# Two routed layers on one core: 128-row products with spreads of the split type in the second layer, and the second layer's preparation placed anew among the first layer's tiles

## The edit

In phase 3 the last chunk's `down_a` and `down` take all 128 rows (the extra rows of weights and of `mh`, `ml` are zero), and the spreads use 128 rows of float32r, the type of the split parts; `sel` is loaded as float32 into a part of `yo` and converted by ScalarE. In group 0 the scalings, sums and gathers of the groups ahead move behind other work. In phase 2 the head's scalings and sums are halved and placed in neighbouring tiles, weight pieces begin at tile 7 and leave out the tiles of the gathers, the last seven stand behind the last tile's gather, the first loads of pieces wait for the first product, one Silu stands ahead of the first tile, `lora_a` moves from tiles 61 and 64 to 71 and 72, and the scaling and sum of group 1's first half from behind the tiles to tiles 71 to 73.

```diff
+    PIECE_AT = [n for n in range(7, NT, 2) if n not in (45, 47, 53, 55)]
+    LOAD_AT = ([n - 6 for n in PIECE_AT] + list(range(66, NT)))[:NQ - PIECES]
...
# phase 2, SyncE
+                sp.wait_ge(gu_done, 1)
                 for q in range(PIECES):
                     load_piece(q)
...
# phase 2, TensorE
-                    if n == 61:
+                    if n == 71:
                         head.lora_a(pe, 0, 0, 0)
-                    if n == 64:
+                    if n == 72:
                         head.lora_a(pe, 0, 0, 1)
...
# phase 2, ScalarE
+                act.wait_ge(hid_zero, 1)
+                nc.scalar.activation(hid[:, 0, 0:1], hid[:, 0, 2 * P - 1:2 * P], ACT.Silu)
...
+                    if n == 41:
+                        head.scale(nc.scalar, 0, 0, (0,))
                     if n == 42:
-                        head.scale(nc.scalar, 0, 0)
+                        head.scale(nc.scalar, 0, 0, (1,))
                     if n == 49:
-                        head.scale(nc.scalar, 0, 1)
+                        head.scale(nc.scalar, 0, 1, (0,))
+                    if n == 50:
+                        head.scale(nc.scalar, 0, 1, (1,))
...
-                head.scale(nc.scalar, 1, 0)
+                    if n == 71:
+                        head.scale(nc.scalar, 1, 0, (0,))
+                    if n == 72:
+                        head.scale(nc.scalar, 1, 0, (1,))
+                        head.split_ua_hi(nc.scalar, 0, 0)
+                head.split_ua_hi(nc.scalar, 0, 1)
...
# phase 2, VectorE
-                    if n == 43:
-                        head.combine(V, 0, 0)
-                    if n == 50:
-                        head.combine(V, 0, 1)
+                    if n in (43, 44):
+                        head.combine(V, 0, 0, (n - 43,))
+                    if n in (51, 52):
+                        head.combine(V, 0, 1, (n - 51,))
...
+                    if n in (72, 73):
+                        head.combine(V, 1, 0, (n - 72,))
-                head.combine(V, 1, 0)
...
# phase 2, GpSimd
-                    if n % 2 == 1:
-                        split_piece(n // 2)
+                    if n in PIECE_AT:
+                        split_piece(PIECE_AT.index(n))
...
+                for q in range(len(PIECE_AT), NQ):
+                    split_piece(q)
                 head.tiles_stored(pool, 2 * (G // P) * E)
                 head.gather(nc.gpsimd, 1, 0, 0)
...
# phase 3
-        cT = m.sb("cT", [NC1, G], BF16)
-        sel = m.sb("sel", [NC1, N_SEL1 * P], BF16)
+        cT = m.sb("cT", [P, G], F32R)
+        sel = m.sb("sel", [P, N_SEL1 * P], F32R)
+        sel_f = yo[:, 1:SUB, :].rearrange("p b d -> p (b d)")[:, 0:N_SEL1 * P]
...
-                    part = (ch[r(c), c % 2, :], cl[r(c), c % 2, :]) if i == 0 else (mh[r(c), c, :], ml[r(c), c, :])
+                    part = (ch[:, c % 2, :], cl[:, c % 2, :]) if i == 0 else (mh[:, c, :], ml[:, c, :])
...
-                        last = mm3(pe, out(b), (tokens(mh[r(c), c, :], b), tokens(ml[r(c), c, :], b)),
-                                   w(W1_BLK + c * BLK1 + 2 * D + 3 * P, D, c), c == 0 and b % 2 == 0, False)
+                        last = mm3(pe, out(b), (tokens(mh[:, c, :], b), tokens(ml[:, c, :], b)),
+                                   w(W1_BLK + c * BLK1 + 2 * D + 3 * P, D), c == 0 and b % 2 == 0, False)
...
# phase 3, ScalarE, one body
-                    if not prev:
-                        head.scale(nc.scalar, g, 1)
                     split_c(t, 0)
                     silu(t, 0, 1)
                     split_c(t, 1)
-                    if ahead:
+                    if not prev:
+                        head.scale(nc.scalar, g, 1)
+                    elif ahead:
                         head.scale(nc.scalar, t + 2, 0)
                     silu(t, 1, 1)
...
                     split_mix(t, 2)
+                    if not prev:
+                        head.scale(nc.scalar, t + 2, 0)
...
+                act.wait_ge(sel_in, 16)
+                nc.scalar.copy(sel[:, :], sel_f).then_inc(sel_made, 1)
                 over_groups_ahead(act, body)
...
# phase 3, VectorE, one body
-                    if not prev:
-                        head.combine(V, g, 1)
                     hidden(t, 1, 1)
                     mix(t, 0)
                     weigh(t, 1, 1, q)
                     mix(t, 1)
+                    if not prev:
+                        head.combine(V, g, 1)
...
-                    if ahead:
+                    if ahead and prev:
                         head.combine(V, t + 2, 0)
...
                     hidden(t, 3, 1)
+                    if not prev:
+                        head.combine(V, t + 2, 0)
...
+                for part in (cT[:, :], mh[HALF:P, C1 - 1, :], ml[HALF:P, C1 - 1, :]):
+                    V.memset(part.bitcast(F32), 0.0).then_inc(rest_zero, 1)
```

More of the change, by code:

```diff
@@ L969, in lora_a, with scale @@
         last.then_inc(self.ua_done, 1)
[L973 to L976, removed]
+    def scale(self, act, g, h, rows=(0, 1)):
+        for b in rows:
+            reach_then(act, self.y_in[b], 16 * (4 * g + 2 * h + 2), self.passed("act"))
+        for b in rows:
             for k in range(2):
@@ L981, in scale @@
                 last = act.activation(self.yg[:, b, k, :], self.yg[:, b, k, :], ACT.Copy, scale=share)
-        last.then_inc(self.scaled, 1)
+        if rows[-1] == 1:
+            last.then_inc(self.scaled, 1)
     def split_x_hi(self, act, g):
@@ L1028, in make_mask, with combine @@
                           ALU.mult).then_inc(self.mask_made, 1)
[L1030 to L1033, removed]
+    def combine(self, dve, g, h, slots=(0, 1)):
+        if slots[0] == 0:
+            if h == 0:
+                dve.wait_ge(self.rows_in, 16 * (g + 1))
+            dve.wait_ge(self.scaled, GATHER_HALVES * g + h + 1)
         half = slice(2 * h, 2 * h + 2)
-        for k in range(2):
+        for k in slots:
             if k:
@@ L1095, in phase_2 @@
     HEAD_PIECES = -(-W1_BLK // P1W)
+    PIECE_AT = [n for n in range(7, NT, 2) if n not in (45, 47, 53, 55)]
+    LOAD_AT = ([n - 6 for n in PIECE_AT] + list(range(66, NT)))[:NQ - PIECES]
+    assert len(LOAD_AT) == NQ - PIECES
     cf_iota = big["cf"][:, 2:2 + E]
@@ L1136, in _ @@
                     sp.dma_start(draw[n], A["wd2"][:, half[n]]).then_inc(down_in, 16)
+                sp.dma_start(head.idx, A["idx1"].partition_broadcast(P)).then_inc(head.idx_in, 16)
+                sp.wait_ge(gu_done, 1)
                 for q in range(PIECES):
                     load_piece(q)
-                sp.dma_start(head.idx, A["idx1"].partition_broadcast(P)).then_inc(head.idx_in, 16)
                 sp.wait_ge(down_lo, 2)
@@ L1144, in _ @@
                         store(n - 2)
-                    if n % 2 == 1 and n // 2 + PIECES < NQ:
-                        load_piece(n // 2 + PIECES)
-                    if n == 52:
+                    if n in LOAD_AT:
+                        load_piece(LOAD_AT.index(n) + PIECES)
+                    if n == 54:
                         head.store_x1(sp, 0)
-                    if n == 56:
+                    if n == 57:
                         head.load(sp, 1)
@@ L1213, in _ @@
                         turn_hidden(n - 1)
-                    if n == 51:
+                    if n == 53:
                         head.turn_x(pe, 0)
-                    if n == 53:
+                    if n == 55:
                         pe.wait_ge(piece_lo, HEAD_PIECES)
                         head.adapters(pe, 0)
-                    if n == 56:
+                    if n == 58:
                         head.project(pe, 0, 0, 1)
-                    if n == 57:
+                    if n == 59:
                         head.project(pe, 0, 1, 2)
-                    if n == 60:
+                    if n == 61:
                         head.router(pe, 0, 0)
-                    if n == 61:
+                    if n == 63:
+                        head.turn_logits(pe, 0)
+                    if n == 71:
                         head.lora_a(pe, 0, 0, 0)
-                    if n == 62:
-                        head.turn_logits(pe, 0)
-                    if n == 64:
+                    if n == 72:
                         head.lora_a(pe, 0, 0, 1)
@@ L1253, in _ @@
                     nc.scalar.copy(dwh[:, half[n]], draw[n]).then_inc(down_hi, 1)
-                act.wait_ge(hid_zero, 1)
                 for n in range(NT + 2):
@@ L1261, in _ @@
                         split_hidden(n - 1)
+                    if n == 41:
+                        head.scale(nc.scalar, 0, 0, (0,))
                     if n == 42:
-                        head.scale(nc.scalar, 0, 0)
+                        head.scale(nc.scalar, 0, 0, (1,))
                     if n == 49:
-                        head.scale(nc.scalar, 0, 1)
-                    if n == 52:
+                        head.scale(nc.scalar, 0, 1, (0,))
+                    if n == 50:
```

(84 more changed lines are left out.)

## The program it belongs to

```python
# layer 0: adapters by sequence, then 8 experts, two per token
c = _L0_cond_ref(x, Wg, Wu, Wd, Ag, Bg, Au, Bu, Ad, Bd, idx7)   # silu(gate)*up, down, each with its adapter
probs = softmax(c @ Wr); w, i = top_k(probs, 2); w = w / sum(w)
x = x + sum_k w_k * (silu(c @ Wg[i_k]) * (c @ Wu[i_k])) @ Wd[i_k]
# layer 1: adapters by sequence, then a dense ffn of hidden width 704 with 8 low-rank experts, two per token
y = x @ W.T + scalings[a] * (x @ A[a].T @ Bm[a].T)              # a: adapter of the sequence
topw, sel = top_k(y @ gate_w.T, 2); topw = softmax(topw over the sequence)
for e in range(8):
    ch = c_e * silu(y @ w_up.T + 2 * y @ up_A[e].T @ up_B[e].T) * (y @ w_gate.T + 2 * y @ gate_A[e].T @ gate_B[e].T)
    mixed += ch;  lora_down += 2 * ch @ down_A[e].T @ down_B[e].T
x = x + mixed @ w_down.T + lora_down
```

## Where the time went without the edit

| | |
|---|---|
| median of three runs | 1246.82 us |
| the profiled execution's own time | 1246.59 us |
| its span in the trace | 1244.8 us |
| TensorE (PE) busy | 1162.1 us (93%) |
| VectorE (DVE), ScalarE (ACT), GpSimd (POOL) busy | 699.0, 440.4, 434.5 us |
| mean granted TensorE clock | 0.977 |
| TensorE busy in 520 to 700 us (phase 2) | 166.9 of 180 us |
| TensorE busy in 720 to 740 us (group 0 of phase 3) | 9.67 of 20 us |
| TensorE busy in 900 to 1240 us (phase 3) | 334.7 of 340 us |

### Profiler output for the unedited kernel

One profiled execution on the slowest core, in us unless ns is written; L12 is line 12 of the kernel. 1 busy time (PEld: TensorE's weight loads), 2 busy tenths in 40 slices (PEclk: granted clock), 3 DMA queues, 4 the chain that ended last, 5 costly groups with the idle time before them and its releaser, 6 DMA issues. The chain is left out here.

```text
span 1244.8 us, 17742 instructions
## 1 busy us (share of the span) xinstructions
PE 1162.1 (93%) x5842; PEld 943.6 (76%) x5842; DVE 699.0 (56%) x1544; ACT 440.4 (35%) x872; POOL 434.5 (35%) x436
## 2 busy tenths in 40 slices
PE   6999999999999995499989769999999999999997
PEld 5877878787878784299978647777777787878776
DVE  4336353635353544576665646667666767675742
ACT  4322323232323222144434335343534343443421
POOL 0123131322222221376774234433434343422322
PEclk9999999999999997599999989999999999999999
DMA  5010100101000000255554220111112121201010
GB/s 210 0 49 5 48 27 26 30 21 30 26 26 26 9 27 17 98 152 148 156 151 118 86 72 18 52 51 51 53 34 67 34 67 34 68 18 34 1 34 17
DMA packets 52382, 68.26 MB, mean 55 GB/s; under 512 B 5835, under 2 KB 44513, under 8 KB 52321
## 3 DMA queue, kind: packets, MB, share of 16 engines
q1 hardware_dynamic: 45793, 49.64, 12.7%
q0 software_dynamic: 6528, 17.83, 5.3%
HBM read 45.44 MB, written 22.02 MB: 54 GB/s over the span
## 5 line engine op out<-in xcount | busy, mean ns | idle before, releaser
L825 POOL TENSOR_TENSOR p_hl<-p_s,p_hh 128x512 fp32r<-128x512 f32 x64 | 84.2, 1316 | 350.9 <-ACT p_hh L584 350.9
L675 DVE TENSOR_TENSOR p_s<-p_s,p_pair 128x512 f32<-128x512 f32 x64 | 43.9, 687 | 150.8 <-ACT p_s L579 149.8
L1922 POOL TENSOR_TENSOR p_cl<-p_s,p_ch 128x512 fp32r<-128x512 f32 (+1 forms) x48 | 67.7, 1411 | 167.5 <-ACT p_ch L1705 167.5
L579 ACT ACTIVATE p_s<-p_pair 128x512 f32<-128x512 f32 x64 | 38.3, 598 | 233.7 <-PE p_pair L107 233.7
L1799 DVE TENSOR_TENSOR p_s<-p_s,p_pair 128x512 f32<-128x512 f32 (+1 forms) x96 | 65.2, 684 | 98.4 <-ACT p_s L1700 95.2
L1922 POOL TENSOR_TENSOR p_ml<-p_mx,p_mh 128x512 fp32r<-128x512 f32 (+1 forms) x48 | 66.4, 1387 | 113.8 <-ACT p_mh L1710 113.8
L105 PE MATMUL p_pair<-w_xl,w_wh 128*128 128x512 f32 x256 | 102.3, 400 | 0.0
L107 PE MATMUL p_pair<-w_xh,w_wh 128*128 128x512 f32 x256 | 101.3, 396 | 0.0
L106 PE MATMUL p_pair<-w_xh,w_wl 128*128 128x512 f32 x256 | 101.3, 396 | 0.0
L1700 ACT ACTIVATE p_s<-p_pair 128x512 f32<-128x512 f32 (+1 forms) x96 | 57.2, 596 | 110.4 <-PE p_pair L107 109.9
L1390 POOL DMA_INDIRECT p_xg<-h,w_tile_tokens x72 | 71.1, 987 | 52.3 <-POOLq L376 36.0
(11 more groups left out here) (344 smaller groups left out, 3275.5 us busy)
## 6 DMA issues: line engine op xcount, KB each, us to landing
y<-p_yb SPq DMA_DIRECT2D x72, 128.0 KB
p_stage<-w SPq DMA_DIRECT2D x36, 121.5 KB, 2.8
w_xraw<-xT SPq DMA_DIRECT2D x8, 512.0 KB, 3.9
h<-p_rows SPq DMA_DIRECT2D x8, 512.0 KB, 3.2
w_h_xc<-x SPq DMA_DIRECT2D x8, 512.0 KB, 4.6
x<-w_h_xc SPq DMA_DIRECT2D x8, 512.0 KB, 3.0
p_yo<-x SPq DMA_DIRECT2D x8, 512.0 KB, 4.0
out<-p_yo SPq DMA_DIRECT2D x8, 512.0 KB, 2.9
```

Of the source, the lines that this page charges most:

```text
L579: nc.scalar.activation(s[:, c % 2, :], pair[c % 2][0][:, :], ACT.Silu).then_inc(s_done, 1)
L675: nc.vector.tensor_tensor(s[:, c % 2, :], s[:, c % 2, :], pair[c % 2][1][:, :], ALU.mult).then_inc(h_done, 1)
L825: nc.gpsimd.tensor_tensor(hl[:, c % RING, :], s[:, c % 2, :], hh[:, c % RING, :], ALU.subtract).then_inc(h_lo, 1)
L1922: nc.gpsimd.tensor_tensor(out, a, b, ALU.subtract).then_inc(sem, 1)
```

## On the chip

New time over old: 0.973, so faster.

The changed kernel takes 1214.81 us (median of four runs, 1214.12 to 1217.12) against 1249.04 us for the kernel before (1246.10 to 1252.92): a ratio of 0.973, 95% interval 0.9712 to 0.9747. The profiled execution took 1217.12 us, its span is 1215.2 us, 29.6 us under that of before; by the medians the kernel is 34.2 us faster. The span can be cut at five places that both traces have: the last product of phase 1, the first product of phase 3, the product that turns the routing weights of group 1 (it transposes them, so that they can be spread), the one that turns those of group 7, and the end.

The account below looks back on a forecast made before the run. The prediction took TensorE to bound phase 3, busy in 334.7 of 340 us late on. Its terms summed as 16 + 8 + 3 + 3 + 2 - 3 = 29 us, giving 1218 us, with a range of 1208 to 1232 us.

Parts of the forecast that it names:

- 24 such steps of 0.095 us: Phase 3, full groups: steps at spreads and 64-row products vanish, 2.3 us a group, some 18 us in eight, 16 taken.
- a change of row count or type: Phase 3, TensorE's stream: it loses about 0.1 us at each step after products change in row count or type.
- moving ScalarE's scaling: Group 0 of phase 3: the scaling goes behind a Silu, ending TensorE's 9.4 us wait and lower-clock start; 8 us taken.
- 3 us wait for group 1's rows: Group 0: TensorE waits about 3 us to turn group 1's rows, whose sum stands behind four VectorE operations.
- halving the head's scalings and sums: Phase 2: TensorE's 7.2 us wait for the split of hidden parts, mostly near these, gives back about 3 us.
- the quieter beginning: Beginning of phase 2: it should give back another 3 us.
- the moved `lora_a`: End of phase 2: the two products fill gaps there, gaining 2 us.
- later gathers: End of phase 2: group 1's gathers land later behind seven pieces, holding ScalarE at tiles 71 and 72; about 2 us lost.
- the larger `sel`: Constant of phase 3's spreads: its larger size with its conversion costs 1 us.

## Looking back

### Why the prediction was right, and which of its steps missed

The main cause of the gain is the row count. A product of 64 or 22 rows between products of 128 rows broke TensorE's stream at either edge, by about 0.1 us ahead of it and 0.1 us behind the first product after the change, and phase 3, where TensorE is busy throughout behind its first group, paid for it in every full group. With nothing but the rows and the type changed the kernel took 1231.25 us against 1250.26 us, 19.0 us less, and a group fell from 64.85 to 62.57 us. The prediction had counted 24 such steps of 0.095 us, 2.3 us a group and 18 us in all, of which it took 16, as other engines might answer later; measured were 2.28 us a full group. In the trace of that kernel the six full groups gave 13.7 us, the stretch behind them 3.3 us, and the first group, where TensorE waits for other engines anyway, only 0.35 us: 17.4 us, between the 18 and the 16.

Of that step one half missed. The prediction put the lost time down to a change of row count or type. The type costs nothing by itself: with spreads (the products that copy a group's routing weights over the partitions) of 128 rows in bfloat16 the kernel took 1215.25 us and a group 62.53 us, as in float32r. With spreads of 22 rows in float32r it took 1229.39 us and a group 64.18 us. So the conversion of the spreads to the split type bought nothing; their 128 rows did. The 64-row products were not put back by themselves. An estimate from the steps before the change: a 22-row spread in bfloat16 lost about 0.29 us at each of four places, 1.2 us of the 2.28 us, which leaves 1.1 us for the 64-row products. The weight loads show what happens: at equal row count the weights for the next product are loaded during the one before, and at a change of row count the load starts only with its own product. The Trainium skill states this as a rule in "TensorEngine Tiling (Array Packing)", Tiling Modes, Key Properties: changing the tiling mode drains TensorE, and 128, 64 and 32 rows are modes there. The trace agrees, with 0.37 us of idle time of the weight loads ahead of a 22-row load; that 22 rows run in the mode of 32 is inferred.

In group 0, the first of phase 3, the prediction gave 8 us for moving ScalarE's scaling, which waits for a gather, behind a Silu that TensorE needs. The mechanism was right: TensorE's wait of 9.4 us went, and the 3 us wait for group 1's rows that was expected in its place came (3.1 us). The size was too large. From the kernel with only the rows and the type changed to the one that has group 0's new order as well, the stretch from the first product of phase 3 to the turning of group 1's routing weights went from 66.04 to 63.00 us, 3.0 us (6.2 us by the medians of the two whole kernels, whose phase 2 scatters by 3 us with the same code). What the prediction did not see is that the same wait comes back smaller. GpSimd's next gathers wait for the sum on VectorE that now stands later (10.1 us idle ahead of the first); ScalarE then waits 5.3 us in the next scaling for them, and a split behind that scaling comes late for TensorE: a second wait of 1.9 us, and about 3 us at the lower clock behind it.

Phase 2 gave more than the 6 us of the prediction (3 us for halving the head's scalings and sums, 3 us for the quieter beginning, 2 us for the moved `lora_a`, less 2 us for later gathers): 10.45 us in the trace, and with phase 2 put back the kernel took 1225.08 us, 10.3 us more than the changed one. The quieter beginning brought 4.05 us, 2.15 us of it a wait of TensorE for the gather of tile 4, which is gone. The term for the halved scalings and sums was the one sized too small: the middle of the phase became 11.4 us shorter. The two `lora_a` that moved out of it are 12 products of 0.23 us, 2.8 us; TensorE's wait for the split of hidden parts fell from 6.3 to 0.5 us there; and of the rest, 11.4 - 2.8 - 5.8 = 2.8 us, about 0.5 us is other idle time and about 1.7 us the clock, which had stood at 0.83 from 640 to 650 us before and is 1.00 throughout now. The prediction had priced the wait in part and left out the clock behind it. The part behind the last tile's turning, for which it had counted 2 us lost to late gathers and 2 us won for `lora_a`, became 5.0 us longer, of which the 2.8 us of the moved products are only a part: net 2.2 us lost, not 0. The conversion of the larger `sel`, the constant factor of the spreads, given 1 us with its load, took 0.73 us on ScalarE, and no wait of TensorE in the trace names it.

So the total, 29 us forecast against 29.6 us by the traces and 34.2 us by the medians, is near partly by luck: group 0 was put too high and phase 2 too low. Whether the halving of the scalings brought the middle's gain, or the earlier gathers and the weight pieces left out beside them, was not run by itself. The traces speak in part for the gathers: before, the two scalings waited 1.1 and 2.7 us for their gathers, and TensorE's longest wait there, 3.1 us, came with the second; after the change no scaling there waits for a gather, and a shorter scaling alone would not take that wait away.

### What to carry to other kernels

Where TensorE sets the time, look at the step from start to start around products with fewer rows: if 64 or 22 rows stand among products of 128, padding with zero rows costs no streaming time, since the columns stay the same (products of 64 rows and of 128 rows both follow their like at 0.23 us), and here saved 2.3 us in 64.85 us. A wait that moves off TensorE's path should be followed on every engine that shares its program order: the sum that was placed later held the next gather, the gather the next scaling, and the scaling a split. A short stall is dearer than its length, because the products behind it may run at the lower clock, as they did for about 3 us behind a wait of 1.9 us here, so price both.

### What the runs showed of the hardware that was not expected

- The type of a 22-row product matters although that of a 128-row one does not: from the spread to the second product behind it bfloat16 takes 0.65 us before the change, float32r 0.76 us, and at 128 rows both take 0.46 to 0.47 us.
- The four products that turn the routing weights (128 rows, 22 columns, bfloat16) keep longer steps around them in every kernel: 0.33 us ahead and 0.34 us behind the first product after them in the changed kernel, though their row count is that of their neighbours. What of them costs this was not tried; fewer columns alone do not, as the router's products of 16 and 8 columns follow each other at 0.23 us.
- In a full group 16 changes of row count became 2. The two left are those around four products of 16 rows that turn the router's logits, and there the steps are still 0.33 us ahead and 0.34 us behind the first product after them. Padding these was not tried.
- After 5.1 us without a product, phase 3 began at a granted clock of 0.53 for 5.15 us. After the 3.1 us wait in group 0 products went on at 0.23 us in the changed kernel, while with phase 2 put back the same wait was followed by 3.4 us at the lower clock; and after the 1.9 us wait products soon went at 0.43 us: the length of one wait alone did not tell whether the clock fell.
